# Adding the expert rows of token tiles 2 to 5 on GpSimd, behind the gathers, in a mixture-of-experts layer

**Profiler page.** The page is one execution under the profiler, slowest core; times in us unless marked ns, Lnnn a source line. Parts: engine busy times, 40 slices in busy tenths (PEclk is TensorE's granted clock), DMA queues, the critical chain, the costliest instruction groups (busy, mean ns, idle before and its releaser), DMA issues.

```text
span 1145.5 us, 26497 instructions
## 1 busy us (share of the span) xinstructions
PE 966.3 (84%) x9056; PEld 578.6 (51%) x9056; DVE 963.6 (84%) x2077; ACT 807.2 (70%) x1506; POOL 641.0 (56%) x974
## 2 busy tenths in 40 slices
PE   5837899999999879898999879898899588988990
PEld 3412454554545445444545435444454486977880
DVE  6858899999999979888999979988799489775568
ACT  1336798898888868787888868787798223567770
POOL 4642355454544775576654776576867447036476
PEclk9958999999999989998999999998899599999996
DMA  5723898999979879897989878796878823447684
GB/s 185 125 41 70 161 189 154 193 192 172 191 143 177 156 125 165 155 193 148 185 141 183 158 124 150 131 184 124 146 138 167 259 86 99 153 145 230 199 256 137
DMA packets 501040, 181.24 MB, mean 158 GB/s; under 512 B 458279, under 2 KB 491303, under 8 KB 500906
## 3 DMA queue, kind: packets, MB, share of 16 engines
q1 hardware_dynamic: 493128, 160.36, 71.2%
q0 software_dynamic: 6144, 16.79, 5.2%
q10 hardware_dynamic: 1634, 2.39, 0.6%
HBM read 39.10 MB, written 27.13 MB: 58 GB/s over the span
## 4 chain that ended last, share of the span: by engine, by line
DVE 36%; PE 26%; issue 12%; POOL 11%; DMA 6%; ACT 6%; SPq 4%; ACTq 0%; POOLq 0%; DVEq 0%
DVE hmax L869 25%; PE banks L528 13%; PE banks L696 3%; ACT words L1265 3%; DMA pT<-words 2%; POOL pU L1443 2%; DMA xn<-y_rows,choose 2%; PE banks L704 2%; DVE sq L768 1%; PE banks L489 1%; POOL x_rows L1534 1%; DMA y_rows<-pU 1%; SPq L1685 1%; SPq L1681 1%; SPq L1680 1%
## 5 line engine op out<-in xcount | busy, mean ns | idle before, releaser
L1265 ACT ACTIVATE words<-banks,nbias,sq 128x1024 uint8<-128x1024 f32 x512 | 616.1, 1206 | 148.1 <-PE banks L528 124.6
L869 DVE TENSOR_REDUCE hmax<-banks 128x1 f32<-128x512 f32 x1024 | 655.0, 683 | 58.4 <-PE banks L528 52.5
L528 PE MATMUL banks<-arena,qT 128*128 128x512 bf16 x2048 | 584.7, 398 | 97.3 <-DVE hmax L869 66.2
L528 PEld LDWEIGHTS banks<-arena,qT 128*128 128x128 bf16 x2048 | 166.3, 100 | 340.3 <-DVE hmax L869 230.3
L1443 POOL CAST pU<-pT 128x1024 bf16<-128x1024 uint8 x256 | 265.5, 1040 | 71.0 <-DMA pT<-words 35.3
L1436 POOL TENSOR_TENSOR nb_t<-umax,sq 128x2 f32<-128x2 f32 x128 | 25.4, 198 | 231.7 <-DVE umax L874 219.9
L552 PE MATMUL banks<-arena,pT 128*128 128x16 bf16 x2048 | 115.4, 170 | 2.8 <-DMA pT<-words 2.7
L552 PEld LDWEIGHTS banks<-arena,pT 128*128 128x128 f16 x2048 | 107.5, 97 | 15.4 <-issue 8.1
L562 PEld LDWEIGHTS banks<-arena,pU 128*128 128x128 bf16 x2048 | 90.3, 97 | 42.7 <-issue 7.7
L554 PE MATMUL banks<-v_corr,minus_offset 128*128 128x16 f16 x1024 | 101.3, 169 | 0.0
L1265 ACT ACTIVATION_READ_ACCUMULATOR words<-banks,nbias,sq 128x1 f32 x512 | 99.3, 194 | 0.0
(11 more groups left out here) (303 smaller groups left out, 1038.3 us busy)
## 6 DMA issues: line engine op xcount, KB each, us to landing
arena<-in_experts SPq DMA_DIRECT2D x33, 384.0 KB, 4.3
pT<-x_rows SPq DMA_DIRECT2D x95, 128.0 KB
y_rows<-pU SPq DMA_DIRECT2D x95, 128.0 KB
pT<-words SPq DMA_TRANSPOSE x256, 3.8
x_rows<-zero_rows SPq DMA_DIRECT2D x16, 256.0 KB, 3.7
xn<-in_ctxT ACTq DMA_DIRECT2D x4, 512.0 KB, 7.4
out_y<-x_sb SPq DMA_DIRECT2D x16, 128.0 KB, 1.8
x_sb<-in_x SPq DMA_DIRECT2D x1, 1920.0 KB, 14.7
```

What stands on the lines that cost most here:

```text
L528: return nc.tensor.matmul(out, qT[:, t % QR, h, :], kT[:, h // 2, k0:k0 + 512], start=True, stop=True)
L869: nc.vector.tensor_reduce(hmax[:, u % MR, m:m + 1], bank(j % 2), AX.X, ALU.max).then_inc(max_out, 1)
L1265: nc.scalar.activation(out, banks[:, b0:b0 + 2, :].rearrange("p m (n o) -> p (m n) o", o=1), ACT.Exp, bias=nbias[:, u % MR:u % MR + 1], sc ...
```

**Starting point.**

| what | value |
|---|---|
| time, median of 3 runs (lowest, highest) | 1140.83 us (1138.09, 1143.41) |
| profiled execution, its own time | 1146.83 us |
| span of the profile | 1145.5 us |
| PE busy | 966.3 us (84%) |
| DVE (VectorE) busy | 963.6 us (84%) |
| ACT (ScalarE) busy | 807.2 us (70%) |
| POOL (GpSimd) busy | 641.0 us (56%) |

**Computes.**

```python
h = layernorm(x)                                   # after the attention block
scores = sqrt(softplus(h @ router_w.T))
_, idx = top_k(scores + expert_bias, 4)
topv = take_along_axis(scores, idx, axis=1)
topv = topv / (topv.sum(axis=-1, keepdims=True) + 1e-20)
probs = zeros((T, 32)).at[arange(T)[:, None], idx].set(topv)
for e in range(32):
    out = out + probs[:, e, None] * swiglu(h, gate_w[e], up_w[e], down_w[e])
out = out + swiglu(h, shared_gate_w, shared_up_w, shared_down_w)
x = x + tanh(g_ffn) * out
```

**Change tried.** The 16 adds of the groups of tiles 2 and 3 and of tiles 4 and 5 leave VectorE. GpSimd does each of them as two instructions on 128x256 float32, a multiplication by the share in place and an addition to x_sb, one add behind each gather: behind gathers 22 to 29 for tiles 2 and 3, and behind gathers 38 to 45 for tiles 4 and 5 (of gathers 0 to 63). VectorE keeps the 48 others in their order. The stores of the four tiles wait for a new semaphore, pool_added. A semaphore of the setup is merged with another.

```diff
--- before.py
+++ after.py
@@ -322,7 +322,21 @@
         ADDED = [[0], [1], [2, 3], [4, 5], [6, 7, 8]]
         add_order = [[(t, k) for k in range(K) for t in tiles] for tiles in ADDED] + [[(t, k) for t in range(EARLY, NT)] for k in range(K)]
         add_group = {tk: n for n, group in enumerate(add_order) for tk in group}
-        add_place = {tk: n for n, tk in enumerate(tk for group in add_order for tk in group)}
+
+
+        POOL_GROUPS = (2, 3)
+        BEHIND = 3
+        pool_adds = [[] for _ in GATHERS]
+        for group in POOL_GROUPS:
+            begin = max(GATHERS.index(tk) for tk in add_order[group]) + BEHIND
+            taken = [n for n in range(len(GATHERS)) if pool_adds[n]]
+            begin = max([begin] + [n + 1 for n in taken])
+            for n, (q, u) in enumerate(sorted((q, u) for u, q in add_order[group])):
+                pool_adds[begin + n].append((u, q))
+        pool_order = [tk for adds in pool_adds for tk in adds]
+        pool_place = {tk: n for n, tk in enumerate(pool_order)}
+        by_vector = [n for n in range(len(add_order)) if n not in POOL_GROUPS]
+        add_place = {tk: n for n, tk in enumerate(tk for n in by_vector for tk in add_order[n])}
 
         def bank(k):
             return banks[:, k, :]
@@ -336,7 +350,7 @@
         rows_in, bias3_out = sem("rows_in"), sem("bias3_out")
         ctx_in = [sem(f"ctx_in{n}") for n in range(4)]
         ident_made, ones_made, iota_made, zero_made = sem("ident_made"), sem("ones_made"), sem("iota_made"), sem("zero_made")
-        rows_zero, zero_st = sem("rows_zero"), sem("zero_st")
+        zero_st = sem("zero_st")
         gate_mm, gate_out = sem("gate_mm"), sem("gate_out")
         stats_out, var_eps, rstd_all_out = sem("stats_out"), sem("var_eps"), sem("rstd_all_out")
         item_mm, item_read, item_whole, item_full = sem("item_mm"), sem("item_read"), sem("item_whole"), sem("item_full")
@@ -378,7 +392,7 @@
         places_out, row_keys_out, pick_out, moved_out = sem("places_out"), sem("row_keys_out"), sem("pick_out"), sem("moved_out")
         y_landed, y_ready = sem("y_landed"), sem("y_ready")
         yg_in = [sem(f"yg_in{n}") for n in range(len(add_order))]
-        row_added, out_st = sem("row_added"), sem("out_st")
+        row_added, pool_added, out_st = sem("row_added"), sem("pool_added"), sem("out_st")
 
         pe, dve, act, pool, sp = (Queue(e) for e in (nc.tensor, nc.vector, nc.scalar, nc.gpsimd, nc.sync))
         vstep, pstep = Steps(dve, dve_step), Steps(pool, pool_step)
@@ -1189,8 +1203,9 @@
                     next(tables, None)
                 if i in sure_at:
                     add_rows(sure_at[i])
-            for n in range(SURE, len(add_order)):
-                add_rows(n)
+            for n in by_vector:
+                if n >= SURE:
+                    add_rows(n)
 
 
 
@@ -1377,7 +1392,7 @@
             nc.gpsimd.memset(minus_offset[:], -OFFSET).then_inc(zero_made, 1)
             nc.gpsimd.iota(iota_i[:], pattern=[[REGION, E]], base=0, channel_multiplier=0).then_inc(iota_made, 1)
             nc.gpsimd.iota(lane_i[:], pattern=[[0, 1]], base=0, channel_multiplier=1).then_inc(iota_made, 1)
-            nc.gpsimd.memset(zero_rows[:], 0.0).then_inc(rows_zero, 1)
+            nc.gpsimd.memset(zero_rows[:], 0.0).then_inc(zero_made, 1)
             pool.wait_ge(iota_made, 2)
             nc.gpsimd.tensor_copy(region0[:], iota_i[:]).then_inc(iota_made, 1)
             nc.gpsimd.tensor_copy(lane[:], lane_i[:]).then_inc(iota_made, 1)
@@ -1609,6 +1624,14 @@
                 nc.gpsimd.indirect_dma_start(
                     out=yg[place_of[t, k]].bitcast(I32), out_offset=None, in_=io["y_rows"].bitcast(I32),
                     in_offset=bass.IndirectOffsetOnAxis(ap=y_i[:, m:m + 1].bitcast(U32), axis=0)).then_inc(yg_in[add_group[t, k]], 16)
+                for u, q in pool_adds[n]:
+                    group = add_group[u, q]
+                    row = yg[place_of[u, q]]
+                    pool.wait_ge(yg_in[group], 16 * len(add_order[group]))
+                    pstep(nc.gpsimd.tensor_scalar(row, row, share[:, u, q:q + 1], None, ALU.mult))
+                    pool.wait_ge(t_shared, u + 1)
+                    pool.wait_ge(pool_added, pool_place[u, q])
+                    nc.gpsimd.tensor_tensor(x_sb[:, u, :], x_sb[:, u, :], row, ALU.add).then_inc(pool_added, 1)
 
 
 
@@ -1637,7 +1660,7 @@
 
         def sync_zero_rows(n):
 
-            sp.wait_ge(rows_zero, 1)
+            sp.wait_ge(zero_made, 5)
             nc.sync.dma_start(io["x_rows"].rearrange("(e r) d -> r e d", e=E)[0:P, 2 * n:2 * n + 2, :],
                               zero_rows[:].unsqueeze(1).broadcast_to([P, 2, D])).then_inc(zero_st, 16)
 
@@ -1693,7 +1716,10 @@
                     if 0 <= i - lag < NTILE:
                         part(i - lag)
             for t in range(NT):
-                sp.wait_ge(row_added, add_place[t, K - 1] + 1)
+                if (t, K - 1) in pool_place:
+                    sp.wait_ge(pool_added, pool_place[t, K - 1] + 1)
+                else:
+                    sp.wait_ge(row_added, add_place[t, K - 1] + 1)
                 nc.sync.dma_start(io["out"].rearrange("(n p) d -> n p d", p=P)[t], x_sb[:, t, :]).then_inc(out_st, 16)
             sp.wait_ge(out_st, 16 * NT)
```

**After the run.** The edit cost 1.6% of the run time.

The kernel with the change took 1158.65 us (1157.12 to 1165.03) against 1142.12 us (1138.09 to 1146.11) before: the ratio is 1.0155, with a 95% interval of 1.0101 to 1.021, so 16.5 us slower.

The account below looks back on a forecast made before the run. The prediction took GpSimd's queue of gathers to bound the end: +20 us moved, -13 us of hold, +6 us of new holds and about 2 us of landing gave +15 us, near 1156 us, range 1147 to 1166 us.

Parts of the forecast that it names:

- That the gathers bound the end: GpSimd's queue of gathers, one every 1.25 us from 1077.24 us on without waiting for expert tiles, bounds the end.
- The price of a pair: GpSimd's multiplication and addition on half the columns, estimated at 0.83 and 0.70 us, with the gaps 1.7 us a pair.
- That four pairs fit into the wait ahead of gather 26, and twelve cost 20 us: Pairs behind gathers 22 to 25, 6.8 us, fit a 7.18 us wait; the other twelve push later gathers back 20 us.
- What the remaining streaks of VectorE hold up: VectorE's remaining groups, streaks of 12 and three times 7 adds, now among late gathers, hold them for about 6 us.
- The hold that is given back: The last gather, read as held up by VectorE's streak of adds, is no longer held: 13 us back.
- The landing behind the last gather: Landing after an undisturbed last gather takes about 2 us more than the 1.8 us seen behind the long one.
- The way to a faster kernel that the prediction named: GpSimd's pairs hidden in waits, VectorE's streak alone sets the end: 6.4 us earlier, about 1134.5 us; chance of faster 0.06.

**Why the prediction was right, and which of its terms missed.**

The kernel became 16.5 us slower (ratio 1.0155, 1.0101 to 1.021) because the adds that went to GpSimd lie in its queue between the gathers, and these gathers set the end: in the traces the gathers behind the pairs came some 29 us later, and 12.9 us came back because the last gather was no longer held. The prediction gave +15 us and 1156 us; 1158.65 us was measured. Its direction and mechanism hold; three of its terms were mis-sized and cancelled in part.

- **That the gathers bound the end.** Right. With the 16 pairs of GpSimd instructions left out and VectorE's list just as short, the kernel was 0.55% faster than before (0.9945, 0.9917 to 0.9974). With the pairs kept as dummies and all 64 adds on VectorE, it was slower by about as much as with the change (1.0125, 1.0048 to 1.0201), and its last gather started 89.50 us after gather 22, as with the change (89.96 us; before 59.32 us). From the end of the last gather to the end of the span it was 6.96 us before and 7.07 us after.
- **The price of a pair.** Too small: 1.7 us was forecast, 2.13 us measured (gather starts 3.38 us apart with a pair between, 1.25 us without). The multiplication took 0.94 us and not 0.83 us, the addition 0.73 us and not 0.70 us, and the next gather stood idle 0.54 us instead of 0.30 us and took 1.02 us instead of 0.95 us.
- **That four pairs fit into the wait ahead of gather 26, and twelve cost 20 us.** The four did not quite fit: gather 26 came 14.05 us after gather 22, before 11.97 us, 2.1 us later. Some 1.6 us of this are the pairs; for the last 0.5 us it waited for its expert tile, which landed later after gather 22 than before (idle 1.06 us, ended by SyncE, against 0.54 to 0.57 us behind the other pairs nearby). The twelve cost 27.3 us up to gather 46, some 2.3 us each with their small waits. Together +29.4 us, where +20 us was forecast.
- **What the remaining streaks of VectorE hold up.** Too large: 6 us forecast, and from gather 46 to the last the queue lost 1.3 us. The groups had become short, and VectorE waited for the gathers more than it stood in their way; only gather 49 was held, for about 1.5 us.
- **The hold that is given back.** Right: the last gather took 13.95 us before and 1.05 us after, 12.9 us back, where 13 us was forecast. The reading that VectorE's back-to-back adds cause it is supported: in four kernels whose streaks end at different times the held gather ends 0.82 or 0.83 us after the streak, and with 16 adds fewer and no pairs the hold was 9.99 us. It isn't isolated: no kernel opened real pauses in a streak and changed nothing else, and a streak of 14 us with pairs among the gathers held none.
- **The landing behind the last gather.** A cost of 2 us was forecast, none was measured: 1.79 us before and 1.78 us after, from the end of the gather to VectorE's first add.

The sum in the traces, lined up at gather 22, is 29.4 + 1.3 - 12.9 = 17.8 us, where 20 + 6 - 13 + 2 = 15 us was forecast. The errors (9 us too small for the pairs, 5 us and 2 us too large for new holds and landing) cancelled in part, so that the time came out so near is luck in part.

The way to a faster kernel that the prediction named, VectorE's shorter streak with the pairs hidden in waits, is worth what it said only if the pairs cost nothing: leaving them out gave 6.3 us, near the forecast 6.4 us. That nearness is luck in part as well: in its trace only 3.9 us were won from gather 22 to the end, as the streak ended 5.0 us earlier and one more gather still had to run behind the hold. VectorE's time was the cheaper one here: with the change it stood idle 21.4 us behind the loop, waiting for gathers.

In the Trainium skill, the page "SBUF — State Buffer", section "Who interferes with whom", has a VectorE instruction with two SBUF inputs contend with a GpSimd instruction that reads SBUF. The traces agree in so far as a gather was held for 9.99 to 13.95 us while such adds of VectorE ran 0.40 us apart, and as VectorE's adds and GpSimd's multiplications slowed each other where they met after the change (four adds 2.49 us instead of 1.66 us, a multiplication 1.17 us instead of 0.94 us). Two to four gathers of each streak passed all the same, with 0.94 to 1.28 us, and no run here separates this contention from another cause of the hold. On the page "GPSIMD Engine Reference", section "3.1 Elementwise — side-by-side cycle accounting", GpSimd needs about 2.6 cycles per element, which at the page's 1.2 GHz gives an estimate of 2.2 ns. The trace agrees: from the addition on 256 columns to the subtraction on 512 the time rose here from 0.73 to 1.27 us, 2.1 ns per column.

**What to carry to other kernels.**

Before work is moved to an engine that looks half idle, look at what that engine does in the stretch concerned: GpSimd was busy for only 56% of the span, but in the 47 us from gather 26 to the start of the last one it began a gather about every 1.25 us and waited for nothing else, and these gathers were the queue that the end waited for. Price the moved operation by what it adds between two neighbours in that queue, 2.13 us here, and not by the two instructions alone, 1.67 us. And where an instruction takes ten times its usual time, look at what another engine does until the moment when it ends.

**What was not expected of the hardware.**

- A streak of VectorE's adds (scalar_tensor_tensor, two SBUF inputs, 0.40 us apart) let two to four gathers of GpSimd pass with 0.94 to 1.28 us and then held one until 0.83 us after its end, up to 13.95 us. Where GpSimd multiplied and added between the gathers, a streak of 14 us held none (1.02 to 1.11 us). Adds that waited for the add before last held it just as long.
- GpSimd's multiplication by a per-row share on 128x256 took 0.94 us, more than half of the 1.51 us that a comparison with a constant took on 128x512; its addition took 0.73 us, against 1.27 us for a subtraction on 128x512.
